# Another order of work between the last attention block and the expert tiles

**Profiler page.** The page is one execution under the profiler, slowest core; times in us unless marked ns, Lnnn a source line. Parts: engine busy times, 40 slices in busy tenths (PEclk is TensorE's granted clock), DMA queues, the critical chain, the costliest instruction groups (busy, mean ns, idle before and its releaser), DMA issues.

```text
span 438.5 us, 7442 instructions
## 1 busy us (share of the span) xinstructions
PE 371.1 (85%) x2498; PEld 201.4 (46%) x2498; DVE 351.2 (80%) x828; ACT 191.8 (44%) x327; POOL 224.5 (51%) x277
## 2 busy tenths in 40 slices
PE   3799999879989867987988888879699799999962
PEld 2694464424334223333334234237476566665641
DVE  0549998799999956999999999958377677775786
ACT  1714964222132273133211232276766766666750
POOL 8941894912121139231057670475007677777890
PEclk9558899989999995999899999996779999999997
DMA  7999999999999959999801110012302333327164
GB/s 248 180 107 107 117 110 133 179 159 188 107 105 95 98 48 104 215 216 101 85 25 52 44 56 14 27 49 76 110 1 62 94 99 103 101 64 232 52 175 120
DMA packets 50550, 46.67 MB, mean 106 GB/s; under 512 B 5217, under 2 KB 46961, under 8 KB 50258
## 3 DMA queue, kind: packets, MB, share of 16 engines
q0 software_dynamic: 21824, 26.19, 48.3%
q1 hardware_dynamic: 27938, 19.99, 16.8%
q10 hardware_dynamic: 752, 0.02, 0.2%
HBM read 82.92 MB, written 13.59 MB: 220 GB/s over the span
## 4 chain that ended last, share of the span: by engine, by line
DVE 45%; PE 35%; ACT 9%; issue 5%; POOL 3%; DMA 1%; ACTq 1%; DVEq 0%; POOLq 0%
DVE c L1189 28%; DVE maskT L907 6%; PE bank L1340 3%; PE bank L1520 3%; PE bank L1466 3%; PE bank L1467 2%; PE bank L1468 2%; PE bank L1552 2%; POOL mask L495 2%; ACT maskT L772 2%; DVE maskT L1256 2%; ACT wts L676 2%; PE bank L1534 2%; PE bank L1571 2%; PE bank L1536 2%
## 5 line engine op out<-in xcount | busy, mean ns | idle before, releaser
L1189 DVE SCALAR_TENSOR_TENSOR c<-bank,r_word,maskT 128x512 f32<-128x512 f32 x256 | 176.1, 737 | 8.6 <-ACT bank L703 6.7
L1466 PE MATMUL bank<-c,Y 128*128 128x512 f16 x256 | 102.8, 402 | 29.8 <-DVE c L1189 28.9
L1468 PE MATMUL bank<-c,Y 128*128 128x512 f16 x256 | 101.9, 398 | 0.0
L1467 PE MATMUL bank<-c,Y 128*128 128x512 f16 x256 | 101.7, 397 | 0.0
L625 POOL DMA_INDIRECT choice_y<-Y,mask x62 | 67.2, 1083 | 46.3 <-DVE Y L1250 29.6
L1466 PEld LDWEIGHTS bank<-c,Y 128*128 128x128 f16 x256 | 26.6, 104 | 96.4 <-DVE c L1189 85.6
L610 POOL DMA_INDIRECT sorted_x<-rows,share x48 | 48.1, 1001 | 31.9 <-DVE share L1149 17.9
L1468 PEld LDWEIGHTS bank<-c,Y 128*128 128x128 f16 x256 | 25.0, 98 | 35.2 <-issue 3.6
L1256 DVE SCALAR_TENSOR_TENSOR maskT<-mask,maskT 128x1024 f16<-128x1024 f32 x16 | 21.9, 1370 | 22.9 <-ACT maskT L772 22.9
L907 DVE STREAM_TRANSPOSE maskT<-mask 128x1024 uint32<-128x1024 uint32 x32 | 39.5, 1233 | 0.0
L567 POOL TENSOR_TENSOR rows<-xn,rows 128x512 f16<-128x512 f32 x5 | 5.8, 1159 | 50.8 <-ACT rows L745 50.8
(11 more groups left out here) (240 smaller groups left out, 750.5 us busy)
## 6 DMA issues: line engine op xcount, KB each, us to landing
mask<-in_adj POOLq DMA_DIRECT2D x64, 128.0 KB, 19.2
mask<-in_adj POOLq DMA_DIRECT2D x16, 512.0 KB, 17.8
mask<-sorted_x SPq DMA_DIRECT2D x31, 132.0 KB, 2.1
sorted_x<-share SPq DMA_DIRECT2D x2, 1584.0 KB, 14.3
maskT<-choice_y SPq DMA_DIRECT2D x10, 256.0 KB, 4.6
share<-in_L_gnn_inlayer SPq DMA_DIRECT2D x2, 1024.0 KB, 6.0
share<-in_x POOLq DMA_DIRECT2D x8, 256.0 KB, 8.8
out<-x SPq DMA_DIRECT2D x8, 256.0 KB, 2.3
```

The lines of the kernel that those rows point to most:

```text
L1189: dve.scalar_tensor_tensor(by_sub(c[:, (s * NK + k) % CR]), by_sub(bank[:, WORDS[par], :]), r_word[:, k:k + 1], at[:, par, :, k // 4, k % ...
L1466: mm(bank[:, par, :], y_hi[:, k], hi, start=(k == 0), stop=False)
L1467: mm(bank[:, par, :], y_hi[:, k], lo, start=False, stop=False)
L1468: mm(bank[:, par, :], y_lo[:, k], hi, start=False, stop=(k == NK - 1)).then_inc(c_used, 1)
```

**Timings so far.**

| | before |
|---|---|
| median of 3 runs | 438.81 us (437.66 to 440.11) |
| the profiled execution's own time | 440.28 us |
| its span in the trace | 438.5 us |
| TensorE busy | 371.1 us (85%) |
| VectorE busy | 351.2 us (80%) |
| ScalarE busy | 191.8 us (44%) |
| GpSimd busy | 224.5 us (51%) |
| granted TensorE clock, 290 to 300, 300 to 310, 310 to 320, 320 to 330 us | 0.81, 0.85, 0.66, 0.83 |
| TensorE busy in the same four stretches of 10 us | 7.10, 9.98, 4.88, 10.00 us |
| granted clock, 330 to 420 us | 1.00 |

**Computes.**

```python
# attention: h = in2 @ W.T + b;  f1 = h @ w1 + b1;  f2 = h @ w2 + b2
logits = f1[:, None] + f2[None, :]
coefs  = softmax(leaky_relu(logits, 0.01) + bias_mat, axis=-1)   # bias_mat: -1e9 where adj == 0
x = x + coefs @ layernorm(x)
# experts, on xf = layernorm(x)
probs = softmax(xf @ gate_w + gate_b)                  # 8 experts, the top two kept
for w1, bb1, w2, bb2, we in experts:                   # 128 -> 256 -> 128
    acc = acc + we[:, None] * (gelu(xf @ w1 + bb1) @ w2 + bb2)
x = x + acc
```

**Change tried.** It moves work between the end of the last block and the first tiles, engine by engine. On ScalarE the exponential of the third routing group (`route_exp(2)`) comes ahead of the first two dense items, with a one-element exponential before it; `post_a` of the last block stands between the second item's GELU and its `high_dense`; each `high_dense` comes right behind its own GELU instead of one item later; `post_c` moves from item 4 to item 7, `post_d` from 7 to 10, and the last routing exponential (`route_exp(3)`) from item 12 to 16. On VectorE the rest of routing group 1 and group 2 are run through before the first two `low_dense`, and the later pieces move to items 8, 12 and 15. On TensorE the dense item 3's `ffn1` comes before `post_a`, and the transposes and gate matmuls move to items 9 and 11.

```diff
-        CHOOSE = 12
+        CHOOSE = 15
+        ROWS_AT, TURN_AT, KEEP_AT, GATE_AT, LOGITS_AT = 7, 9, 10, 11, 12
 # ScalarE, inside the last supertile
                     if p == 6 and s == NS - 1:
                         act.wait_ge(turned, NS * NP)
                         act.wait_ge(c_ready, s * NK)
-                        for j in range(EARLY):
-                            gelu_dense(j)
-                            high_dense(j)
+                        act.activation(warm[:], eps[:], ACT.Exp)
                         route_exp(2)
+                        gelu_dense(0)
+                        high_dense(0)
+                        gelu_dense(1)
+                        post_a(s, par)
+                        high_dense(1)
...
-            post_a(NS - 1, 1)
 # ScalarE, loop over the items
                     gelu_dense(m)
-                if i > EARLY and ITEMS[i - 1][0] == "dense":
-                    high_dense(ITEMS[i - 1][1])
+                    high_dense(m)
                 if i == 3:
                     post_std(NS - 1)
-                if i == 4:
+                if i == ROWS_AT:
                     post_c(NS - 1)
-                if i == 7:
+                if i == KEEP_AT:
                     post_d(NS - 1)
-                if i == CHOOSE:
+                if i == CHOOSE + 1:
                     route_exp(3)
-            high_dense(ND - 1)
 # VectorE
+            for _ in routers[1]:
+                pass
+            for _ in routers[2]:
+                pass
             for j in range(EARLY):
                 low_dense(j)
-            for _ in routers[2]:
-                pass
...
+                if i == 4:
+                    post_b(NS - 1, 2)
+                    dve.wait_ge(post_step, (NS - 1) * POST + 2)
+                    post_b(NS - 1, 3)
                 if i >= LAG:
                     finish(ITEMS[i - LAG])
                 if kind == "tile":
                     low(m)
-                if i == 4:
-                    post_b(NS - 1, 2)
-                    dve.wait_ge(post_step, (NS - 1) * POST + 2)
-                    post_b(NS - 1, 3)
-                if i == 5:
+                if i == ROWS_AT + 1:
                     post_c(NS - 1)
-                if i == 9:
+                if i == LOGITS_AT:
                     post_d(NS - 1)
-                if EARLY <= i < FIRST:
-                    for _ in range(3):
-                        next(routers[1], None)
                 if i == CHOOSE:
                     route_a(3)
-                if i > CHOOSE:
+                if i > CHOOSE + 1:
                     next(routers[3], None)
 # TensorE
-                elif i >= EARLY:
+                elif i >= EARLY and i != EARLY + 1:
                     ffn1_dense(i, m)
                 if i == EARLY:
+                    ffn1_dense(i + 1, m + 1)
                     post_a(NS - 1)
...
-                if i == 6:
+                if i == TURN_AT:
                     post_b(NS - 1)
-                if i == 8:
+                if i == GATE_AT:
                     post_c(NS - 1)
```

**Forecast.** No engine's throughput bounds the passage from last block to first tile: engines wait for one another and ScalarE's order decides. Terms -2 - 5 - 2 + 2 - 1 - 1 = -9 us, one allowed back, give 430.5 us, range 427 to 434.5.

**Effect.** Run time went down by 2.5%.

The changed kernel takes 427.98 us (median of 3 runs, 427.16 to 430.25) against 438.81 us; the ratio is 0.975 with a 95% interval of 0.971 to 0.979, so 10.8 us less. The profiled execution took 427.98 us, its span is 426.2 us. The profiled execution of before was one of its slower ones (440.28 us), so differences between the two traces come out 1.5 us larger than those of the medians.

A forecast was written before the change was run, and what follows sets the result against it.

The forecast's parts named there:

- The exponential under the last block: -2 us: At the passage's start, exponential and table load run under the last block, so oT starts near 294, not 295.86 us: -2 us.
- The clock, 1 to 3 us: Between last block and first tile, fewer pauses should keep the clock nearer 1.00, worth 1 to 3 us.
- The rows leave the passage: -5 us: Before the first tile, ScalarE loses the 2.67 us nmr wait and 1.65 + 0.63 us of layernorm rows: -5 us.
- About 2 us given back among the tiles, 2 us regained by the late exponential and at the end: Rows among tiles cost 1.5 to 2 us; late exponential saves its 0.86 us wait, unstacked halves 1 to 2 us.
- The strongest way to the other side: New order only trades waits, clock stays throttled, first tile no earlier, rows' 2.3 us lost: 441 us; slower given 0.03.

**Why the prediction was right, and where it was not.**

The prediction said 430.5 us, from a first tile 8 to 10 us earlier, about 2 us given back among the tiles and about 2 us regained behind them. The time is 427.98 us, within its range and 2.5 us under its likeliest value. The first tile came as forecast; which parts brought it, and what carried it to the end, was in part other than the prediction said.

**The main cause.** The gain is the earlier start of the tiles, carried to the end by GpSimd. Counted from the end of the last block's coefficients, the first tile's rows are copied at 20.7 us instead of 29.8, and GpSimd writes the first tile's result at 30.9 us instead of 41.6, so 10.7 us earlier. From there GpSimd has a list with next to no gaps, 62 writes at 1.27 us and more each, its sums, and 9.1 us of closing, 106.7 us before and 106.2 us after the change. Its end came 11.3 us earlier (137.0 us instead of 148.3). The program's end came 13.0 us earlier in the two traces, because before the change the stores had ended 1.7 us behind GpSimd and now end ahead of it; the medians confirm 10.8 us of these 13.0, and the traced execution of before lay 1.5 us above its median. That GpSimd sets the end of the changed kernel was shown by leaving its six sums out: the kernel became 3 us faster, and the end went back to the stores.

**"The exponential under the last block: -2 us."** The copy oT, with which TensorE's work on the last block's sums begins, was to come 2 us earlier, and it came 2.1 us earlier. With the start of the passage alone put back (exponential, post, VectorE's routing and the first matmuls of item 3) the changed kernel lost 3.3 us, and done alone in the kernel before the start gained 3.9 us; the prediction's sum for oT and the clock was 3 to 5 us. In part this agreement is luck. Done alone, the start brought the first tile's copy 6.6 us earlier, more than the sum; then TensorE paused for 4.1 us and ran at half speed for some 6 us, GpSimd's first result came only 5.8 us earlier, and GpSimd waited once more, 1.71 us, behind the last exponential.

**"The clock, 1 to 3 us."** Fewer pauses were to keep it nearer to full speed: right. TensorE was granted half its speed, the lower of its two levels (1.2 and 2.4 GHz), for most of 296 to 303 us and 313 to 323 us before the change, behind pauses of 2.9 and 2.0 us, and full speed from 290 to 330 us after it. Its price shows in the way from the first tile's copy to GpSimd's first result: 10.1 to 10.2 us in the six traces with a clock of 1.00 from 310 to 320 us, 11.3 to 12.6 us in the four with 0.66 to 0.84 (two of which also hold a pause of over 3 us). In the nearest pair, the changed kernel and the same with the last exponential one item earlier, all work up to that result is the same; it took 10.2 us at a clock of 1.00 and 11.7 us at 0.84, so 1.5 us. Single executions of the kernel before point the same way: the ten with a mean clock of at most 0.93 took 440.5 us on average, the seven with at least 0.95 took 438.7 us; that is an association, not a test. The length of a pause alone doesn't decide: a pause of 2.9 us was followed by a fall before the change and by none with the layernorm rows and the upper halves both put back, and in the nearest pair the clock fell in one trace and not in the other behind nearly the same pauses (1.5 and 0.8 us, 1.6 and 0.8 us).

**"The rows leave the passage: -5 us."** This step failed in its size. It added a wait of 2.67 us and 2.3 us of work on the layernorm rows, as if the wait belonged to the rows. But the rows wait for nmr (the negative mean over the deviation, which VectorE computes), and nmr stood on VectorE behind the previous item's low half, which waited for ScalarE's high half, and behind a sum of 1.1 us. The change also put nmr ahead of that sum and each high half right behind its own GELU. With the rows alone put back ScalarE went into them without waiting, the first tile came 1.0 us later, and the ratio was 0.9753 against 0.975; with rows and halves both back a wait of 1.85 us returned, and the first tile came 1.4 us later. So the halves remove that wait even with the rows where they were, and so does moving the rows: the two stand in for each other, and undoing one by one makes each look like nothing. Nor did the two together matter much at the end. That kernel measured 1.8 us slower, within the noise, and its GpSimd ended no later than the changed kernel's; VectorE's longer list ended it. That the first tile still came 9.1 us earlier, as predicted, is due above all to the start of the passage (6.6 us earlier when it was done alone, 3.4 us later when it alone was undone).

**"About 2 us given back among the tiles, 2 us regained by the late exponential and at the end."** The places were right, but what counted was whether GpSimd waits. The three tiles around the rows took 8.5 us instead of the 6.7 of later ones (copies at 313.5 and 322.0 us), and GpSimd, which needs 2.5 us or more for a tile's two writes where a tile takes 2.2 us, lost nothing by it. The late exponential's wait had reached GpSimd before the change, as its only long gap (1.58 us where others are 0.30), and that gap is gone; with the wait put back one item earlier the gap came back at 1.01 us, and the ratio was 0.9737, so its worth is below what these runs can tell. The shorter end of VectorE's list brought nothing that could be measured, since GpSimd ends later: with the halves put back behind the next GELU the ratio was 0.9748. The prediction stopped at the chain of waits, which named VectorE's sums as the end; GpSimd, which ended only 1.7 us ahead of the stores, is not in that chain.

**The strongest way to the other side** (the clock stays throttled, the first tile no earlier) did not come: clock 1.00, first tile 9.1 us earlier.

What stays open: every ratio here is known to 0.2 to 0.4%, so parts worth up to 2 us alone can't be told from nothing. And the gain is not fully divided. The start alone gave 3.9 us; with nmr ahead of the sum and the last exponential four items later as well it was 1.2%, or some 5 us, more, the largest step that these runs show. In the traces of these two kernels TensorE's pause fell from 4.1 to 2.9 us, its clock stayed at 1.00 instead of half, and GpSimd's wait of 1.71 us was gone; how much each is worth was not taken apart.

**What to carry to other kernels.**

Look at the end of every engine, closing drain included, and note by how much the second latest misses the end; a faster main path gains no more than that unless it moves the other engine's list too. An engine that works without a gap to the end passes on what lets it begin earlier, and hides what happens beside it. A wait in front of an operation belongs to whatever is late, not to the operation, so two changes that both remove it are worth it once. Undoing parts one at a time shows what is needed, doing one alone shows what is sufficient, and only both together show parts that stand in for each other.

**What the runs showed of the hardware.**

GpSimd's closing drain ended 9.0 to 9.1 us behind its last work in every kernel here, a sum or a scattered write (416.91 to 426.0 us, 427.55 to 436.6, 405.8 to 414.9). VectorE's and ScalarE's ended within 0.1 us of their last operation in the two main traces (VectorE's record, 0.73 us long, began with its last sum of 0.69 us).

A switch of ScalarE's table took 1.28 us, and the operation behind it began at once (a load at 294.43 us before the change, its exponential at 295.72 us). The page "ScalarE: Activation LUTs" of the Trainium skill (What ACT_TABLE_LOAD costs) gives 1283 ns for the load, which agrees, and about 1380 ns of drain beside it, which these traces don't show.

VectorE's low half of a dense item took 1.21 to 1.23 us in all ten last items of the changed kernel without GpSimd's sums, and 2.67 us in the changed kernel where it met two of them (at 405.90 us). The page "SBUF — State Buffer" of the Trainium skill (SBUF: two separate sides) says that a VectorE operation with two inputs in SBUF and a GpSimd operation that reads SBUF exclude each other for a whole instruction. The size agrees: the 1.45 us lost are about one GpSimd sum of 1.28 us.
